# A depthwise pass whose loads, stores and reloads go in four parts of 28 partitions each

**Profile.** The page is one execution under the profiler, slowest core; times in us unless marked ns, Lnnn a source line. Parts: engine busy times, 40 slices in busy tenths (PEclk is TensorE's granted clock), DMA queues, the critical chain, the costliest instruction groups (busy, mean ns, idle before and its releaser), DMA issues. The chain is left out here.

```text
span 2813.2 us, 54957 instructions
## 1 busy us (share of the span) xinstructions
PE 2412.2 (86%) x21392; PEld 1635.7 (58%) x21392; DVE 1602.8 (57%) x2851; ACT 1323.9 (47%) x2312; POOL 299.2 (11%) x188
## 2 busy tenths in 40 slices
PE   0028999999999999999699999967886999999998
PEld 0016666666666666665366666657884555555555
DVE  8955565646464656564677777721112555555555
ACT  3225252424252424240577777721114666666664
POOL 2323130303030303030000000000000000000000
PEclk9998999999999999999899999988998999999999
DMA  9976666666666666661565665579994545454553
GB/s 391 418 312 225 231 237 233 228 230 217 231 222 230 225 236 220 233 226 67 180 205 198 202 203 195 195 272 373 374 343 169 195 171 197 163 195 168 188 181 112
DMA packets 277427, 639.34 MB, mean 227 GB/s; under 512 B 14737, under 2 KB 162705, under 8 KB 276113
## 3 DMA queue, kind: packets, MB, share of 16 engines
q1 hardware_dynamic: 261200, 560.29, 57.6%
q0 software_dynamic: 16064, 76.55, 7.0%
HBM read 459.15 MB, written 177.64 MB: 226 GB/s over the span
## 5 line engine op out<-in xcount | busy, mean ns | idle before, releaser
L605 PE MATMUL pc<-xh,wdh 128*128 128x392 f16 x1536 | 512.2, 333 | 49.8 <-DVE wdl L507 28.8
L605 PE MATMUL pc<-xh,wdl 128*128 128x392 f16 x1536 | 511.8, 333 | 1.0 <-issue 1.0
L605 PE MATMUL pc<-xl,wdh 128*128 128x392 f16 x1536 | 512.5, 334 | 0.0
L507 DVE SCALAR_TENSOR_TENSOR wdl<-pm,wdh 128x512 f16<-128x512 f32 x384 | 264.9, 690 | 402.9 <-ACT wdh L453 395.4
L453 ACT ACTIVATE wdh<-pm 128x512 f16<-128x512 f32 x384 | 227.3, 594 | 564.9 <-PE pm L592 564.9
L592 PEld LDWEIGHTS pm<-bg,wr 128*128 128x128 f16 x9216 | 332.2, 100 | 86.1 <-DMA wr<-wpair 22.6
L592 PE MATMUL pm<-bg,wr 128*128 128x64 f16 x9216 | 345.0, 196 | 29.6 <-DMA wr<-wpair 28.9
L1059 PE MATMUL pq<-dq,tz 128*128 128x224 f32 x1024 | 210.8, 371 | 59.4 <-issue 37.0
L520 DVE SCALAR_TENSOR_TENSOR xg<-pc,xg 128x392 f32<-128x392 f32 x384 | 203.9, 559 | 77.3 <-PE pc L605 77.2
L1059 PEld LDWEIGHTS pq<-dq,tz 128*128 128x128 f32 x1024 | 205.4, 202 | 64.8 <-issue 39.3
L605 PEld LDWEIGHTS pc<-xh,wdh 128*128 128x128 f16 x1536 | 150.9, 98 | 136.2 <-issue 51.8
(11 more groups left out here) (143 smaller groups left out, 3602.1 us busy)
## 6 DMA issues: line engine op xcount, KB each, us to landing
wr<-wpair SPq DMA_DIRECT2D x384, 512.0 KB, 4.2
vd<-dt SPq DMA_DIRECT2D x32, 1024.0 KB, 6.1
tz<-gd SPq DMA_DIRECT2D x16, 2048.0 KB, 19.7
dq<-vd SPq DMA_DIRECT2D x8, 4096.0 KB, 25.8
od<-ot SPq DMA_DIRECT2D x8, 3584.0 KB, 22.1
hq<-hd SPq DMA_DIRECT2D x32, 896.0 KB, 5.8
wt<-od SPq DMA_DIRECT2D x32, 896.0 KB, 4.7
xs<-in_x SPq DMA_DIRECT2D x32, 784.0 KB, 23.1
```

What stands on the lines that cost most here:

```text
L507: dve.scalar_tensor_tensor(wdl[:, H, :, u, :], pm[u % 4][:, :].rearrange("p (b m) -> p b m", b=GS), 1.0 / GSC, wdh[:, H, :, u, :], ALU.mul ...
L605: last = pe.matmul(pc[k][:, 0:NT], wk[:, H, i, u, :], xk[:, i, c, k, dy:dy + IMG, :], start=(c == dy == 0 and wk is wdh and xk is xh), sto ...
```

**Starting point.**

- median of three runs: 2815.76 us
- profiled execution, its own time: 2814.73 us
- its span in the profile: 2813.2 us
- TensorE busy: 2412.2 us (86%)
- VectorE / ScalarE busy: 1602.8 us (57%) / 1323.9 us (47%)
- depthwise pass, first load issued to last store landed: about 1856 to 2135 us
- mean DMA rate in 2050 to 2100 us: 385 GB/s

**Reference program.**

```python
x = x + _L0_conv_ref(_gn(x), ...)              # 3x3 convolution, weights mixed per image
# layer 1, on _gn(x):
q, k, v = jnp.split(qkv, 3, axis=1)            # 1x1 projection, 256 channels each
q, k = _feature_map(q), _feature_map(k)
vkT = jnp.einsum('bin,bjn->bij', v * scale, k * scale)
attn = jnp.einsum('bij,bjn->bin', vkT, q) / z  # then divided by its rms, times norm_w
dw = lax.conv_general_dilated(v_img, dwc_w, window_strides=(1, 1), padding='SAME',
                              feature_group_count=d) + dwc_b     # 5x5, one filter per channel
x = x + (jnp.einsum('bdhw,cd->bchw', attn + dw, proj_w) + proj_b)
```

**Modification.** The loads of values take, from round 2 on, only the 28 partitions of pixels in each group of 32, as four transfers in place of one; the first two rounds still fill both buffers whole. The store of a round and the reload of an image in the attention take the 28 partitions that hold pixels of the result, also as four transfers. The counts of the waits follow. `wt` is set to zero by VectorE at the start of the attention stage, and the first reload waits for that. Here FC is 32, FP is 4 and IMG is 28.

```diff
             def values(q):
                 need(sp, d_full, QW // 2 * (q - 1))
-                sp.dma_start(dq[:, q % 2].rearrange("p s c j -> p (s c j)"),
-                             vd[q].rearrange("p s m -> p (s m)")).then_inc(q_in[q % 2], 16)
+                parts = [slice(0, P)] if q < 2 else [slice(FC * k, FC * k + IMG) for k in range(FP)]
+                for px in parts:
+                    sp.dma_start(dq[px, q % 2].rearrange("p s c j -> p (s c j)"),
+                                 vd[q, px].rearrange("p s m -> p (s m)")).then_inc(q_in[q % 2], 16)
...
-                sp.dma_start(od[:, q].rearrange("s p m -> p s m"),
-                             ot[:, q % 2].rearrange("p s c j -> p s (c j)")).then_inc(o_out[q % 2], 16)
+                for k in range(FP):
+                    px = slice(FC * k + FC - IMG, FC * k + FC)
+                    sp.dma_start(od[:, q, px].rearrange("s p m -> p s m"),
+                                 ot[px, q % 2].rearrange("p s c j -> p s (c j)")).then_inc(o_out[q % 2], 16)
...
-                        pe.wait_ge(q_in[q % 2], 16 * (q // 2 + 1))
+                        pe.wait_ge(q_in[q % 2], 16 + 16 * FP * (q // 2))
...
-                sp.dma_start(wt[:, par].rearrange("p (q c) j -> p q (c j)", q=QC), o.rearrange("q p m -> p q m")).then_inc(wt_in[par], 16)
+                for k in range(FP):
+                    px = slice(FC * k + FC - IMG, FC * k + FC)
+                    sp.dma_start(wt[px, par].rearrange("p (q c) j -> p q (c j)", q=QC),
+                                 o[:, px].rearrange("q p m -> p q m")).then_inc(wt_in[par], 16)
...
             load(0, 0)
+            sp.wait_ge(wz_ok, 1)
             load_conv(0, 0)
...
+            dve.memset(wt[:, :, :, :].rearrange("p a c j -> p (a c j)"), 0.0).then_inc(wz_ok, 1)
             slot(0, 0, 0, "first")
...
-                    pe.wait_ge(wt_in[rp], 16 * (rh + 1))
+                    pe.wait_ge(wt_in[rp], 16 * FP * (rh + 1))
```

More of the change, by code:

```diff
@@ L1042, in _ @@
             for k in range(2):
-                sp.wait_ge(o_out[k], 16 * (QC // 2))
+                sp.wait_ge(o_out[k], 16 * FP * (QC // 2))
         @block.tensor
@@ L1073, in _ @@
                 if 2 * n % QW == 0 and q >= 2:
-                    act.wait_ge(o_out[q % 2], 16 * (q // 2))
+                    act.wait_ge(o_out[q % 2], 16 * FP * (q // 2))
                 act.wait_ge(d_full, n + 1)
@@ L1082, in _ @@
                 if (2 * n - 2) % QW == 0 and q >= 2:
-                    dve.wait_ge(o_out[q % 2], 16 * (q // 2))
+                    dve.wait_ge(o_out[q % 2], 16 * FP * (q // 2))
                 dve.wait_ge(d_full, n + 1)
@@ L1120, in attention @@
         hq_in, vk_in, wt_in, xr_in, o_out = [[sem(f"{n}{k}") for k in range(2)] for n in ("hq_in", "vk_in", "wt_in", "xr_in", "x_out")]
-        tf_ok, tsq_ok, kmb_ok = [sem(n) for n in ("tf_ok", "tsq_ok", "kmb_ok")]
+        tf_ok, tsq_ok, kmb_ok, wz_ok = [sem(n) for n in ("tf_ok", "tsq_ok", "kmb_ok", "wz_ok")]
         asq_ok, fs_ok, sf_ok, yh_ok, yl_ok, xr_ok, ro_ok, dv = [sem(n) for n in (
```

**After the run.** Change in run time: +3.7%.

The median of the changed kernel is 2919.43 us against 2815.03 us: a ratio of 1.0367, with a 95% interval of 1.0349 to 1.0385. The forecast was 2817 us, in a range of 2800 to 2830 us.

What follows compares the result with a forecast made beforehand. The prediction took transfers to bound the depthwise pass; 0 us for bytes saved, reloads and memset off the path, and 1 us allowed for 42 more transfers summed to +1 us: 2817 us, 8 times in 10 between 2800 and 2830 us.

Steps and rivals of the forecast that it cites:

- What bounds the pass: Depthwise pass: transfers set the pace; a round takes 32.0 us, TensorE works 26.5 us and idles about 5 us.
- What counts is the fullest engine: Depthwise loads and stores: bytes shared over 16 DMA engines; the fullest keeps 8 partitions in four parts, giving 0 us.
- How 28 partitions are shared: Parts in the depthwise pass: some engine gets 2 partitions in each; a cited rule has 28 partitions use 14 engines.
- The bytes saved: Depthwise pass: 512 KB less in six loads, 448 KB less in eight stores, on engines that would wait: 0 us.
- the strongest way to end faster: Depthwise transfers: all engines or a common limit share the saving, 18 us, so 2798 us; chance of over 0.2% faster 0.27.
- The slower way that was foreseen: Depthwise pass: short parts drain engines at each end, 0.3 us for each of 42, 2829 us; over 0.2% slower 0.32.
- Reloads and memset: Attention: reloads issued 20.4 us ahead of the next, and the memset, both stay off the path.

**Why the prediction was wrong.**

**The main cause.** The change sends the values and results in parts of adjacent partitions, and such parts move at about half the rate. With nothing else moving, a store of all 128 partitions at once ran at 338 GB/s; in four parts of 28 adjacent partitions it ran at 169, of 32 adjacent ones at 194, and in two parts of 64 adjacent ones at 195. Four parts of 32 partitions taken in steps of 4 over all 128 ran at 335 GB/s. The whole kernel follows: four parts of 32 adjacent partitions took 2918.35 us, and the same four transfers with the partitions in steps of 4 took 2814.11 us, beside 2815 us of the kernel before and 2919.43 us of the change. The depthwise pass is bound by transfers, so its rounds went from 32.0 to 48.4 us, six times, and its last round with its store took 7.6 us more; that is the loss of 104 us. With the stores alone put back to 128 partitions the kernel took 2874.6 us: the stores account for 45 us of the loss, and the loads of values for 59.

**Why adjacent partitions are slow.** The Trainium skill, "SBUF — State Buffer", in "Door 1: The DMA port swizzle", states this rule: SBUF has sixteen ports for transfers, with four adjacent partitions on one, partitions 32 higher on the same port, and those 64 higher on another. By it the parts of 28 adjacent partitions reach 7 ports, 32 reach 8, 64 reach the same 8, and 32 in steps of 4 over all 128 reach all 16. The traces agree: 169 GB/s over 7 is 24.1, 194 over 8 is 24.2. (Over 16 ports, 338 GB/s is only 21.1 for each, so something else limits the whole store; what it is was not looked for.) The partitions of a part could not be moved without moving its rows in DRAM as well, so a limit on the DRAM side was not excluded by a run of its own. Two things speak against it. Adjacent parts were slow both in loads of 32 KB per partition and in stores in packets of 896 B. And in the last store of the change the rate rises, to 241 GB/s, only where a part in the lower 64 partitions gives way to one in the upper 64, and not where two parts of one half meet.

**What bounds the pass: right.** The prediction said that transfers set the pace of a round and that TensorE idles 5 us in it. The loss is wholly in TensorE's idle time, which grew to 22 to 25 us before a round, and to 18 us before the last one, while the work of a round stayed at 24 to 27 us.

**"What counts is the fullest engine": the step that failed.** The prediction counted partitions per DMA engine, found 8 before and after, and took an unchanged count for an unchanged time: 0 us for the loads and stores in parts, where they measured 104 us more. That holds only if an engine moves its packets at the same speed wherever they lie. In the changed kernel the engines were busy for 0.94 of the time in a round and moved 229 GB/s in place of 377: in the last store one packet of 896 B took some 70 ns in place of 44 (an estimate from the shares of busy time, 0.83 and 1.04, and the rates, 169 and 338 GB/s). It took as long in parts of 32 and of 64 adjacent partitions, at shares of 0.96 and 0.95 and 194 and 195 GB/s. The count had to be made a second time, by the port that a partition lies on (the rule above), and for one part at a time. Over all four parts every port gets its share; but the parts come one after another, and by that rule each reaches half of the ports or fewer.

**How 28 partitions are shared: the count of engines fits, its worth does not.** The prediction took the busiest engine to get 2 partitions of each part, and cited a rule by which 28 partitions use 14 engines. The engines' share of busy time in the last store was 0.83 with 28 adjacent partitions and 0.96 with 32; with partitions in steps of 4 it was 0.87 with 28 and 1.04 with 32. Fourteen of 16 is 0.875. The trace does not tell which engine moved a packet, so the number of engines is inferred from the share. The Trainium skill, "DMA: Bandwidth & Descriptors", on why a DMA increments its semaphore by 16, has that rule, and the ratios, 0.83 to 0.96 (0.86) and 0.87 to 1.04 (0.84), agree with it. But the prediction made of it "as before", 0 us. With partitions in steps of 4, 28 in each part (partitions 112 to 127 are then left out in place of the padding) took 2857.47 us where 32 took 2814.11: 28 in place of 32 cost 43 us in place of nothing. Of the fall from 335 to 257 GB/s two idle engines explain a fall to 293; the rest was not isolated.

**The bytes saved: worth nothing, for more reasons than were given.** The prediction gave 0 us for them, and named 2798 us as the strongest way to end faster, had all engines shared the saving. One transfer of partitions 0 to 111, which saves the same eighth of the bytes and divides over 16 engines, took 2835.6 us, 0.68% more than before. So the saving was not there to be had in this form either; why its rounds took 34.8 us, and not the 29.4 that their bytes would take at 377 GB/s, was not found out.

**The slower way that was foreseen: it cost nothing here.** The prediction saw a danger in the engines draining at the end of each short part, 0.3 us for each of 42 more transfers. The four parts of 32 partitions in steps of 4 have the same 42 more transfers, and their ratio to the kernel before is 0.9994 (0.9982 to 1.0005).

**Reloads and memset: right.** Both stay off the path. Equal stretches of 611 us in the attention hold the same 4017 matmuls and 587.4 us of TensorE's work with and without the change. Setting the tile of the reloads to zero takes 3.04 us at the start of the stage and holds back a reload that nobody waits for yet; the stage even took 1.8 us less.

**The range.** It ended at 2830 us because the only slow mechanism considered was one of fixed costs per transfer. For a pass of some 279 us bound by transfers, a change in which partitions a transfer spans puts the rate itself in question, and halving it on the transfers concerned cost 104 us.

**What to carry to other kernels.**

Where transfers bind, ask of every transfer by itself which partitions it spans, before counting its bytes: 28, 32 or 64 adjacent partitions ran at 169 to 195 GB/s, the whole 128 at 338. Padding in SBUF is cheap by comparison; moving all 128 partitions in one transfer took less time than each of the three ways of moving an eighth less that were tried (2815 us for 2919, 2857 and 2836). If a tile must be moved in parts, take partitions in steps over the whole tile, and a number of them that 16 divides: four parts of 32 in steps of 4 cost nothing, where 28 in steps of 4 cost 43 us. Splitting along the free axis was not tried.

**What the runs showed of the hardware that was not expected.**

- Small parts do reach the full rate if they are spread: 32 partitions in steps of 4 stored at 335 GB/s. It is the place of the partitions and not their number that halves it. The Trainium skill, "SBUF — State Buffer", in "Can I just issue two DMAs to hit both halves?", says that only a transfer spanning all 128 partitions hits all 16 ports. If spanning means a contiguous tile, this run speaks against it.
- Transfers queued one behind another in the last store hardly help each other. There is one short overlap: the bump from 166 to 241 GB/s in the last store of the changed kernel stands in the middle of its 19 us, where the second part ends and the third, on the other half of the partitions, begins. Parts of 32 and of 64 adjacent partitions show it at the same place, to 264 and 270 GB/s. Outside the bump the rates are about 165 GB/s with 28 and 189 with 32 adjacent partitions, or 23.6 for each of 7 and of 8 ports.
- 112 adjacent partitions, on engines nearly as busy as with 128 (share 1.02 for 1.04), moved 310 GB/s in their last store where 128 moved 338, and 317 in a round where 128 moved 377.
